# A two-block transformer on eight cores: one weight transfer split by use, the q/k/v projection in two steps, and a new order of the steps

## What was changed

- The projection weights come in two transfers, queries' and keys' columns (512 KB) and then values' (256 KB), where there were two of 384 KB by row chunk. The queue's order is now head, wmodT, wqk, x1, consts, wv; it was head, wmodT, wqkv0, wqkv1, consts, x1.
- ScalarE's `wq_high` covers queries and keys only; a new `wv_high` does the values for both chunks.
- `qkv_mm` becomes `qk_mm` and `v_mm`, `qkv_out` becomes `qk_out` and `v_out`, each with its own semaphore. The rotary steps wait for `qk_out` alone.
- `PLAN` is another order of all steps, from the first to the last, and `WARM` has 8 entries with 45 matmuls where it had 12 with 54. The head of the order, before (-) and after (+), and the rest of the diff:

```diff
-silu_c; ln_root 0 0; silu_T; ln_stats 0 0; tri; ln_norm 0 0; wq_high 0; mod_out 0 0 0; ln_T 0 0 0; ln_T 0 0 1; qkv_mm
-0; qkv_mm 1; wq_high 1; silu_row; wq_rest 0; wq_rest 1; wq_low 0; ln_lo 0 0 0; ln_lo 0 0 1; ln_T 0 1 0; ln_root 0 1;
-wq_low 1; ln_out 0 0 0; ln_out 0 0 1; rotate 0; tables; ln_stats 0 1; rotate 1; pad_rows 0; qkv_out 0; pad_rows 1;
-ln_norm 0 1; rms_cos 0; rope 0; ln_T 0 1 1; rms_cos 1; rotate 2; rotate 3; qkv_out 1; pad_rows 2; ln_out 0 1 0; mod_mm
-1 1 0; mod_mm 0 1 0; mod_mm 1 0 1; rms_mean 0; rms_exp 0; ln_out 0 1 1; qk_high 0; rope 1; rms_root 0; qk_high 1;
-ln_lo 0 1 0; ln_lo 0 1 1; mod_mm 0 0 1; qkv_mm 2; qkv_out 2; rms_scale 0; qkv_mm 3; pad_rows 3; qkv_out 3; rms_scale
-1; qk_low 0; heads_out 0 0; heads_out 0 1; heads_out 0 2; heads_T 0 0; heads_out 0 4; heads_T 0 1; heads_T 0 2;
-heads_T 0 4; heads_T 0 5; heads_out 0 5; rms_exp 1; mod_out 1 1 0; qk_low 1; mod_out 1 0 1; mod_out 0 0 1; mod_out 0 1
...
+silu_c; ln_root 0 0; ln_stats 0 0; mod_out 0 0 0; silu_row; silu_T; wv_high; wq_rest 0; wq_high 0; ln_T 0 0 0; wq_rest
+1; tri; ln_T 0 0 1; wq_high 1; wq_low 0; qk_mm 0; v_mm 0; qk_mm 1; v_mm 1; ln_out 0 0 0; ln_out 0 0 1; ln_T 0 1 0;
+ln_T 0 1 1; ln_root 0 1; mod_mm 1 1 0; mod_mm 0 1 0; rotate 0; ln_norm 0 0; qk_out 0; v_out 0; qk_out 1; v_out 1;
+rotate 1; ln_lo 0 0 0; ln_lo 0 0 1; wq_low 1; tables; ln_stats 0 1; pad_rows 0; pad_rows 1; ln_norm 0 1; rms_exp 0;
+ln_out 0 1 0; ln_out 0 1 1; rms_cos 0; rms_cos 1; qk_high 0; rms_mean 0; rms_root 0; rotate 2; qk_high 1; mod_mm 1 0
+1; ln_lo 0 1 0; ln_lo 0 1 1; mod_mm 0 0 1; qk_out 2; v_out 2; rope 0; rope 1; qk_mm 2; v_mm 2; qk_mm 3; v_mm 3;
+rms_scale 0; rms_scale 1; rotate 3; mod_out 1 1 0; qk_out 3; v_out 3; heads_T 0 0; heads_T 0 1; heads_T 0 2; heads_T 0
+4; mod_out 1 0 1; mod_out 0 0 1; mod_out 0 1 0; heads_out 0 0; heads_out 0 1; mod_mm 1 0 0; qk_low 0; heads_T 0 5;
...
...
 WARM = [
-    (('rope', 3), 3),
-    (('mod_out', 1, 0, 0), 4),
-    (('heads_out', 1, 7), 7),
-    (('att_out', 0), 4),
-    (('ln_root', 1, 1), 6),
-    (('ln_norm', 2, 0), 2),
-    (('sparsify', 1, 0, 2), 2),
-    (('conv_taps', 1), 4),
-    (('sparsify', 1, 1, 3), 3),
-    (('x_silu', 0, 0), 4),
-    (('conv_first', 2), 5),
-    (('decay', 0, 3), 10),
+    (('rms_mean', 1), 5),
+    (('heads_out', 0, 6), 4),
+    (('ln_stats', 1, 0), 5),
+    (('sparsify', 1, 0, 1), 5),
+    (('causal', 1, 1, 5), 6),
+    (('residual', 1, 1), 4),
+    (('x_silu', 0, 2), 9),
+    (('x_silu', 1, 2), 7),
 ]
 
 
...
@@ -450,10 +444,10 @@
 
             load("head", first[:, 0:H_END + TPH * D], head)
             load("wmodT", wmodT_s[:], wmodT)
-            for c in range(DC):
-                load(f"wqkv{c}", wq_raw[:, c], wqkv[:, c])
+            load("wqk", wq_raw[:, :, 0:2 * D], wqkv[:, :, 0:2 * D])
+            load("x1", first[:, H_END + TPH * D:], x1)
             load("consts", cst[:], consts)
-            load("x1", first[:, H_END + TPH * D:], x1)
+            load("wv", wq_raw[:, :, 2 * D:], wqkv[:, :, 2 * D:])
             load("wmod0", wmod0_s[:, 0], wmod0[:, 0])
             load("wmod1", wmod0_s[:, 1:4], wmod0[:, 1:4])
             for half in range(2):
@@ -462,6 +456,7 @@
             for i in range(FC // 2):
                 load(f"wgu0{i}", raw[:, 2 * i:2 * i + 2], wgu0[:, 2 * i:2 * i + 2])
             load("wdn", wdn_s[:], wdn0)
+            sp.wait_ge(*all_of("wq_rest"))
             sp.wait_ge(*done("rotate", TILES - 1))
             sp.wait_ge(*done("rms_cos", TILES - 1))
             load("w2", w2a[:], w2t)
@@ -491,7 +486,7 @@
 
             def rotate(t):
 
-                pool.wait_ge(*done("qkv_out", t))
+                pool.wait_ge(*done("qk_out", t))
                 pool.wait_ge(*done("tables"))
                 if t >= TPH:
                     pool.wait_ge(*done("rope", t - TPH))
@@ -508,7 +503,7 @@
 
             def wq_rest(c):
 
-                pool.wait_ge(*done("wq_high", c))
+                pool.wait_ge(*done("wv_high"))
                 v = slice(2 * D, 3 * D)
                 g.tensor_tensor(wq_lo[:, c, v], wq_raw[:, c, v], wq_hi[:, c, v].bitcast(F32), ALU.subtract).then_inc(sig["wq_rest"], 1)
 
@@ -617,14 +612,19 @@
                 a.copy(silu_row, ps("silu_T")[:, 0:D]).then_inc(sig["silu_row"], 1)
 
             def wq_high(c):
-                act.wait_ge(came[f"wqkv{c}"], 16)
-                a.copy(wq_hi[:, c], wq_raw[:, c]).then_inc(sig["wq_high"], 1)
+                act.wait_ge(came["wqk"], 16)
+                a.copy(wq_hi[:, c, 0:2 * D], wq_raw[:, c, 0:2 * D]).then_inc(sig["wq_high"], 1)
+
+            def wv_high():
+                act.wait_ge(came["wv"], 16)
+                a.copy(wq_hi[:, :, 2 * D:], wq_raw[:, :, 2 * D:]).then_inc(sig["wv_high"], 1)
 
             def split(w, i):
 
                 act.wait_ge(came["wproj" if w else f"wgu0{i}"], 16)
                 if w == 0 and i == 0:
-                    act.wait_ge(*done("qkv_mm", TILES - 1))
+                    act.wait_ge(*all_of("qk_mm"))
+                    act.wait_ge(*all_of("v_mm"))
                 whole, hi, _ = split_parts(w, i)
                 a.copy(hi, whole).then_inc(split_high, 1)
 
@@ -651,14 +651,16 @@
                     last = a.activation(hf[:, c, o:o + step], src, ACT.Identity, bias=sh, scale=sc)
                 last.then_inc(sig["ln_out"], 1)
 
-            def qkv_out(t):
-                act.wait_ge(*done("qkv_mm", t))
-                if t == 0:
-                    act.wait_ge(pool_ready, POOL_READY)
-                qk = ps("qk", t)[:]
+            def qk_out(t):
+                act.wait_ge(*done("qk_mm", t))
+                qk = ps("qk_mm", t)[:]
                 a.activation(rr[:, t].rearrange("p a h d -> p (a h d)"), qk, ACT.Square)
-                a.copy(qn[:, t].rearrange("p a h d -> p (a h d)"), qk)
-                a.copy(vp[:, t, :, 0:HD], ps("v", t)[:, 0:D].rearrange("p (h d) -> p h d", d=HD)).then_inc(sig["qkv_out"], 1)
+                a.copy(qn[:, t].rearrange("p a h d -> p (a h d)"), qk).then_inc(sig["qk_out"], 1)
+
+            def v_out(t):
+                act.wait_ge(*done("v_mm", t))
+                act.wait_ge(pool_ready, POOL_READY)
+                a.copy(vp[:, t, :, 0:HD], ps("v_mm", t)[:, 0:D].rearrange("p (h d) -> p h d", d=HD)).then_inc(sig["v_out"], 1)
 
             def rms_exp(b):
 
@@ -841,7 +843,9 @@
 
                 dve.wait_ge(*done("ln_out", n, b, c))
                 if n and c == 0:
-                    dve.wait_ge(*(done("qkv_mm", TPH * b + TPH - 1), all_of("gu_mm", 1, b))[n - 1])
+                    if n == 1:
+                        dve.wait_ge(*done("v_mm", TPH * b + TPH - 1))
+                    dve.wait_ge(*(done("qk_mm", TPH * b + TPH - 1), all_of("gu_mm", 1, b))[n - 1])
                 cols = cols_of(n, b)
                 h = hf[:, c, 0:cols.stop - cols.start]
                 link(v.tensor_copy(h_hi[:, c, cols], h))
@@ -895,7 +899,7 @@
 
             def rms_cos(t):
 
-                dve.wait_ge(*done("qkv_out", t))
+                dve.wait_ge(*done("qk_out", t))
                 dve.wait_ge(*done("tables"))
                 link(v.tensor_reduce(qk_ss[:, t], rr[:, t].rearrange("p a h d -> p (a h) d"), AX.X, ALU.add))
                 tab = rope_c[:, t].unsqueeze(2).broadcast_to([P, 2, NH, HD])
@@ -1129,17 +1133,23 @@
                     last = tr(ps("ln_T", n, b, c)[:, P * i:P * i + P], xn[:, b, t % TPH, P * c:P * c + P], ident)
                 last.then_inc(sig["ln_T"], 1)
 
-            def qkv_mm(t):
+            def qk_mm(t):
                 ts = slice(P * t, P * t + P)
-                for u, o, n in (("qk", 0, 2 * D), ("v", 2 * D, D)):
-                    claim(pe, u, t)
-                    for c in range(DC):
-                        if u == "qk":
-                            pe.wait_ge(*done("ln_lo", 0, t // TPH, c))
-                        pe.wait_ge(*done("wq_low" if u == "qk" else "wq_rest", c))
-                        last = mm3(ps(u, t)[:, 0:n], h_hi[:, c, ts], h_lo[:, c, ts], wq_hi[:, c, o:o + n], wq_lo[:, c, o:o + n],
-                                   c == 0, c == DC - 1)
-                last.then_inc(sig["qkv_mm"], 1)
+                claim(pe, "qk_mm", t)
+                for c in range(DC):
+                    pe.wait_ge(*done("ln_lo", 0, t // TPH, c))
+                    pe.wait_ge(*done("wq_low", c))
+                    last = mm3(ps("qk_mm", t)[:], h_hi[:, c, ts], h_lo[:, c, ts], wq_hi[:, c, 0:2 * D], wq_lo[:, c, 0:2 * D], c == 0, c == DC - 1)
+                last.then_inc(sig["qk_mm"], 1)
+
+            def v_mm(t):
+                ts = slice(P * t, P * t + P)
+                claim(pe, "v_mm", t)
+                for c in range(DC):
+                    pe.wait_ge(*done("ln_lo", 0, t // TPH, c))
+                    pe.wait_ge(*done("wq_rest", c))
+                    last = mm3(ps("v_mm", t)[:, 0:D], h_hi[:, c, ts], h_lo[:, c, ts], wq_hi[:, c, 2 * D:], wq_lo[:, c, 2 * D:], c == 0, c == DC - 1)
+                last.then_inc(sig["v_mm"], 1)
 
```

(75 more changed lines are left out.)

8 lines of the change are left out of this document (4 added, 4 removed).

## The computation

```python
mod = (silu(c) @ wmod).reshape(2, 6, 1, 256)          # shifts, scales and gates; the gates are kept off zero
h = layernorm(x) * (1 + ca) + sa
x = x + ga * attention(h)     # 16 heads of 16, q/k rmsnorm, rotary, causal softmax, output projection
h = layernorm(x) * (1 + cb) + sb
x = x + gb * ffn_2to4(h)      # silu(h @ wg) * (h @ wu), the 2 largest of each 4 kept, @ w_down
# second block, with its own mod
x = x + ga * ssm(h)           # in_proj, causal conv of 4 taps, silu, dt, diagonal scan, gate, out_proj
x = x + gb * ffn_fwht(h)      # silu(h @ W1.T) * (h @ W3.T), Walsh-Hadamard transform, @ W2.T
```

## The kernel as it stood

| what | value |
| --- | --- |
| time before, median of 3 | 198.24 us (198.14 to 199.13) |
| the profiled execution: its own time | 198.98 us |
| its span on the slowest core (3) | 197.3 us (194.2 to 197.3 over the cores) |
| busy: TensorE, VectorE, ScalarE, GpSimd | 84%, 66%, 52%, 39% |
| slices 3 to 5 of 40, 10 to 25 us (page) | 365, 313, 347 GB/s |
| one pass over two row tiles: `ln_norm` | 0.73 us |
| one chunk: transposes of `ln_T`, scaling `ln_out` | 0.56 us, 0.57 us |
| one chunk: `h_hi`, `h_lo` | 0.29 us, 0.43 us |
| waits of 27 to 46 us: TensorE (L1163, head transposes) for VectorE's `modT`, L881 | 1.2 us, once |
| loads of ScalarE's function tables | 11, 1.28 us each; two around `neg_a`, at 114.2 and 125.0 us |

### One profiled run, no edit

How to read it: one execution, slowest core, us unless ns; L and a number is a source line. 1 busy time by engine, 2 the same in 40 slices (tenths; PEclk the granted TensorE clock), 3 DMA queues, 4 the chain that set the end, 5 groups by cost and what they waited for, 6 DMA issues and landing times.

```text
span 197.3 us, 3449 instructions; the slowest of 8 cores (194.2 to 197.3 us)
## 1 busy us (share of the span) xinstructions
...
## 2 busy tenths in 40 slices
...
GB/s 174 220 365 313 347 242 5 0 213 2 5 1 14 203 2 2 3 2 3 1 107 3 292 133 3 0 0 0 2 3 0 2 3 0 0 0 0 3 0 27
DMA packets 3248, 13.29 MB, mean 67 GB/s; under 512 B 384, under 2 KB 672, under 8 KB 2848
## 3 DMA queue, kind: packets, MB, share of 16 engines
...
...
## 4 chain that ended last, share of the span: by engine, by line
PE 46%; issue 21%; DVE 16%; DMA 5%; ACT 5%; POOL 4%; SPq 2%; POOLq 0%; DVEq 0%; ACTq 0%
PE pv_bank L1272 5%; PE pv_bank L1222 5%; PE bank L1103 5%; DMA cst<-in_consts 4%; PE bank L1205 4%; PE bank L1295 4%; PE bank L1163 4%; PE bank L1179 4%; PE bank L1104 3%; PE bank L1105 3%; ACT PT L708 2%; DVE mx L937 2%; PE bank L1183 2%; POOL att L500 2%; PE bank L1272 2%
## 5 line engine op out<-in xcount | busy, mean ns | idle before, releaser
L937 DVE TENSOR_REDUCE mx<-bank 128x1 f32<-128x384 f32 (+3 forms) x44 | 25.5, 634 | 12.5 <-PE bank L1183 12.4
L708 ACT ACTIVATE PT<-bank 128x512 f32<-128x512 f32 x40 | 20.9, 603 | 11.0 <-PE bank L1205 11.0
L507 POOL TENSOR_TENSOR ln_rs<-ln_ve,ln_half 128x2 f32<-128x2 f32 (+1 forms) x7 | 4.7, 676 | 47.6 <-DVE ln_ve L828 47.5
L1103 PE MATMUL bank<-h_hi,gua_hi 128*128 128x256 f32 x64 | 19.1, 299 | 1.4 <-DVE h_lo L848 1.4
L1104 PE MATMUL bank<-h_lo,gua_hi 128*128 128x256 f32 x64 | 18.1, 282 | 0.0
L1105 PE MATMUL bank<-h_hi,gua_lo 128*128 128x256 f32 x64 | 18.0, 282 | 0.0
L721 ACT ACTIVATE sg<-bank 128x256 f32<-128x256 f32 x20 | 7.5, 385 | 15.5 <-PE bank L1105 10.2
L602 ACT ACT_TABLE_LOAD x11 | 14.1, 1283 | 1.0 <-PEq L1450 0.8
L1103 PEld LDWEIGHTS bank<-h_hi,gua_hi 128*128 128x128 f32 x64 | 12.2, 190 | 3.2 <-issue 2.4
L651 ACT ACTIVATE hf<-bank,modT 128x256 f32<-128x256 f32 (+1 forms) x10 | 5.1, 545 | 17.2 <-PE bank L1129 14.8
L1103 PE MATMUL bank<-wq_hi,h_hi 128*128 128x512 f32 (+1 forms) x16 | 7.6, 473 | 7.6 <-DVE h_lo L848 7.6
...
## 6 DMA issues: line engine op xcount, KB each, us to landing
...
raw<-in_wgu SPq DMA_DIRECT2D x4, 512.0 KB, 16.8
...
```

Source lines behind the costliest of these rows:

```text
L708: last = a.activation(PT[:, slot, s], ps("st", b, g, u, s)[:], ACT.Exp)
L937: last = v.tensor_reduce(mx[:, group(b, g), t, 2 * i + s:2 * (i + n) - 1 + s:2], ps("mx", b, g, u, s)[:, 0:n * w].rearrange("p (j k) -> p ...
L1103: mm(dst, a_hi, b_hi, start=first, stop=False)
```

## Timing with the edit

New time over old: 1.0224, so slower.

The changed kernel takes 202.75 us (202.23 to 203.11, 4 runs) against 198.19 us (197.58 to 199.13, 4 runs): a ratio of 1.0224, 95% interval 1.0177 to 1.0271, so 4.5 us slower. 197.0 us was forecast, with a range up to 199.6. A time here is the median of all executions, a ratio that of the fast ones alone, so the two need not divide out: in a few executions some cores get a lower clock and the time is longer (217.17 us in one, at a granted clock of 0.82 on its slowest core).

A forecast was written before the change was run, and what follows sets the result against it. From 15.65 to 35.77 us TensorE was taken as the bound (busy 18.89 of 20.17 us), not the copies released sooner. The terms summed as 198.24 + 1.2 - 1.2 - 1.0 - 0.2 = 197.0 us, range 194.8 to 199.6.

The forecast's parts named there:

- the late start: Start: VectorE's norm behind the weights' subtraction moves the first projection matmul from 15.65 to about 16.8 us, +1.2 us.
- TensorE's wait of 1.2 us ahead of the head transposes: Heads: TensorE's wait for VectorE's `mod_out` goes, as those steps now run while ScalarE copies, -1.2 us.
- Nine fewer warming matmuls: Rest: 0.215 us each, 1.9 us in all; half fills waits either way, so -1.0 us.
- the decay rates elsewhere: Rest: their two table loads leave ScalarE near 114 and 125 us, idle or beside matmuls there, -0.2 us.
- All other moves: Rest of the order: the other moves are swaps whose sum is taken as zero, called the weakest term.
- The rival: Slower kernel: late start in full, heads waiting for `qk_low`, lower clock; about 199.8 us; slower by over 0.5% given 0.26.

## Review

### Why the prediction was wrong

197.0 us was forecast, 1.2 us less than before; the kernel took 202.75 us against 198.19, a ratio of 1.0224, 4.5 us slower. The main cause is the new order of steps inside the attention, from about 54 to 113 us. In the traces (medians over the cores) the changed kernel is 0.9 us behind when the first scores are made and 4.2 us when the attention's last sum is copied out. With the norm moved ahead of the weights the kernel ran at 1.0067 of the time before, and with the old order and warming matmuls put back in that stretch as well (and the decay rates kept among the exponentials) at 0.9910: 3.1 us for this stretch alone. The second cause is the late start: with the norm alone moved the ratio went from 1.0224 to 1.0067, 3.1 us by the ratio, while the trace shows 1.7 us of it carried through the attention; with the old order in the attention the same move brought 0.5 points (1.0156 to 1.0109, with intervals that overlap). So by ratios the two causes weigh the same, and the traces make the order the larger. With both put right the kernel is 1.8 us under the time before, which is what the rest of the change gives: 3.1 + 3.1 - 1.8 = 4.4 us.

The clock is not behind the 3.0 us of the attention. From the first scores to the last sum, cores that held full clock took 59.0 us with the new order (seven of eight) and 56.0 us before, and 55.8 us with the old order put back. On top of that, one core of eight in the changed kernel, its slowest, got half its clock from 68.6 to 72.0 us and took 60.6 us; four of eight did so with the norm alone moved, one of eight with the old order throughout, none before. Whether the new order brings this about stays open.

- *The first projection matmul would start at 16.8 us instead of 15.65, as VectorE's norm stands behind the subtraction of the weights.* The path was right, and the time was 16.61 us on the slowest core, in part by luck. The terms given add up to 16.6, not 16.8 (14.0 + 0.73 + 0.56 + 0.57 + 0.72). The norm began at 13.29 us, not 14.0, as the copy of the values' weights could start at 11.40; and from there to the matmul it took 3.3 us, not 2.6. The path could be read from the order of two engines' queues: VectorE's norm behind a weight subtraction, that behind a ScalarE copy, that behind another copy waiting for the last of six transfers. The Trainium skill, "Trainium Architecture — The Big Picture", section "Inside one NeuronCore", says that each engine has its own instruction stream and that the engines meet only at semaphores. The trace agrees: VectorE idled 4.19 us ahead of a step whose data it did not yet have, with the norm ready behind it.
- *TensorE's wait of 1.2 us ahead of the head transposes would go.* The wait went: no core shows it after. But this step failed as a gain, for the wait was a fact of three of the eight cores before (cores 0, 3 and 5, the slowest among them); on the other five the last projection ended after `mod_out` (VectorE's sums for scale and shift) was done. On the slowest core the transposes start at 35.97 us instead of 35.77, nearly as forecast; but the median over the cores of the end of the first of them moved from 35.21 to 36.80 us, 1.6 us later, no less than the start.
- *Nine fewer warming matmuls would bring 1.0 us, the decay rates elsewhere 0.2 us.* Neither shows. Behind 113 us, where the new order has 31 warming matmuls and the old 36, the lag stays at 4.2 us and ends at 4.5. Six fewer stand in the attention, where no run takes them apart from the order, and two more ahead of it. No gain shows from taking the decay rates away from where they stood before. They cost time where they stood on the path: in one experiment they fell between two `silu` steps, and moving them away took the ratio from 1.0109 to 0.9910.
- *All other moves were swaps with a sum of zero.* This step failed most. The text called it the weakest term, yet gave it no price; the attention alone held 3.3 us of it (3.0 at full clock). Three places of it are seen in the traces. First, three products for the row maxima of one group (`max_mm 1 0 4`, `5` and `6`) stand in a row on TensorE, where before `pv_mm` and `out_T` filled the time in which VectorE frees their banks; then `pv_mm` and `out_T` stand ahead of the last one, `max_mm 1 0 7`. Behind it two products of the next group (`max_mm 1 1 1` and `1 1 2`) stand ahead of the transpose that the negative maxima (`neg_out 1 0`) are made from, where before they stood behind it, and VectorE has one more row maximum ahead of `neg_out 1 0`: its lag is 2.6 us, where it was 1.0 a few steps earlier. Second, `max_mm 1 1 4` stands behind all seven scores of the group before, which wait for exponentials; before, it stood behind five of them. Its maxima lag 4.4 us. Third, between `neg_out 1 1` and `score_mm 1 1 0`, the start of the last chain of the attention, pass 5.4 us instead of 4.1, as one more gate and up product stands between. TensorE's waits show the banks: from 60 to 114 us they sum to 7.2 us with the norm alone moved and to 3.5 us with the old order put back in the attention (slowest core of each). That these three make up the whole is read from the traces, not shown by runs: how the loss divides among them stays open, since the kernel with the old order from 80 us on alone had waits of its own (ratio 1.0303).
- *The rival gave 199.8 us for a late start, a later `qk_low` (VectorE's low part of queries and keys) and fewer warming matmuls.* It had the right side and one of the two causes, the late start. Its other two did not come: from 27 to 46 us TensorE waited for nothing on any core, and the mean granted clock was no lower (0.965 to 0.983 against 0.964 to 0.965). It had nothing for the order of the attention, and so not the size.

The split projection itself is not to blame. With the old order throughout, the new transfers and steps ran at 0.9883 of the time before. ScalarE copied the queries' and keys' weights at 9.2 us there (core 2), and at 11.9 us in the changed kernel, where the copy of the values' weights stands ahead.

On table loads: the Trainium skill, "ScalarE: Activation LUTs", section "What ACT_TABLE_LOAD costs", puts a switch at about 1283 ns for the load and 1380 ns for a drain. The load agrees with the rows (1.28 us). The drain does not show: in the experiment with the decay rates between two `silu` steps, 3.1 us passed from the end of one `silu` to the start of the next, with two loads and two small steps between; an estimate with the page's two drains added is about 5.8 us. The measurement decides.
